# A third column from the on-chip table in layer 0 of a two-layer graph network, and its copy for layer 1 by DMA

## The diff under test

Layer 0 takes three columns of each sixteenth group from `table_t` instead of two. Its 48 chunks of a period are dealt by a table, step by step, as (ScalarE, VectorE): 30 to ScalarE, 18 to VectorE, none in the sixteenth step; before, each engine had one chunk in each of the sixteen steps. `flush` loads one number per group and works out the second. The copy of layer 1's table from `sums` to `table_t` was made by five ScalarE copies spread over the last steps of layer 0; it is now made by two DMAs within SBUF, issued once all messages have been added, and the end of layer 0 waits for them.

```diff
@@ constants
-COLS = (2, 4)
+COLS = (3, 4)
 OWN_FROM = (1, 0)
-KEEP = 5
+KEEP = 2
+DEALT = ((2, 1), (2, 1), (2, 1), (2, 1), (2, 2), (2, 1), (2, 2), (2, 1), (2, 2), (2, 1), (2, 1), (2, 1), (2, 1), (2, 1), (2, 1), (0, 0))
...
-        bases = sb("bases", [1, GROUPS, 2], I32)
-        base_i = bases[:, :, 0]
+        base_i = sb("base_i", [1, GROUPS], I32)
...
-                        dve.tensor_copy(bases[:, :, 1], ahead).then_inc(flag_ok, 1)
...
@@ edge_stages
-            def filler(n):
+            def fillers(k):
 
                 if layer == 0:
-                    return dve if n % 2 == 1 else act
-                return dve if n % 8 in (1, 4, 6) else act
+                    return [act] * DEALT[k][0] + [dve] * DEALT[k][1]
+                return [dve if n % 8 in (1, 4, 6) else act for n in range(k * cols, (k + 1) * cols)]
+
+            def chunks_of(eng):
+
+                by = [e for k in range(PACE) for e in fillers(k)]
+                assert own is None or len(by) == cols * CHUNKS
+                return [n for n in range(len(by)) if by[n] is eng]
+
+            def chunks_at(k):
+
+                before = sum(len(fillers(m)) for m in range(k))
+                return range(before, before + len(fillers(k)))
...
@@ fill
-                for n in range(k % PACE * cols, (k % PACE + 1) * cols):
-                    if filler(n) is not eng:
+                for n in chunks_at(k % PACE):
+                    if n not in chunks_of(eng):
                         continue
-                    c, mine = n // CHUNKS, [o for o in range(cols * CHUNKS) if filler(o) is eng and o // CHUNKS == n // CHUNKS]
+                    c, mine = n // CHUNKS, [o for o in chunks_of(eng) if o // CHUNKS == n // CHUNKS]
...
@@ flush
-                several = 2 if counts is not None else 1
-                places = nc.values_load_multi_w_load_instructions(
-                    bases[0:1, bass.ds(se.item(i, k), 1), 0:several].rearrange("a g t -> a (g t)"), engines=[dve.engine],
-                    min_val=0, max_val=N, skip_runtime_bounds_check_because="the bases are those of nodes or N")[1]
-                first = places[0]
+                first, = nc.values_load_multi_w_load_instructions(
+                    base_i[0:1, bass.ds(se.item(i, k), 1)], engines=[dve.engine], min_val=0, max_val=N,
+                    skip_runtime_bounds_check_because="the bases are those of nodes or N")[1]
                 if counts is not None:
-                    place = nc.s_assert_within(places[1], 0, COUNTS - WINDOW, skip_runtime_bounds_check_because=
+                    moves = (k - READY) // PACE + 1
+                    place = nc.s_assert_within(first - ((i + moves) * GROUP - PAD), 0, COUNTS - WINDOW, skip_runtime_bounds_check_because=
...
@@ node_stages_0
-            def keep_table(n):
-
-                def stage(i, k):
-                    if not is_loop(i) and k == BATCHES - 2:
-                        filled_act, filled_dve = own["kept"]
-                        act.wait_ge(filled_act, (OWN_GROUPS - OWN_FROM[0]) * COLS[0])
-                        act.wait_ge(filled_dve, (OWN_GROUPS - OWN_FROM[0]) * COLS[0])
-                        act.wait_ge(c["init"], BATCHES - 2)
-                        ends = first_node(BATCHES - 2)
+            def keep_table(i, k):
+
+                if not is_loop(i) and k == BATCHES - 2:
+                    filled_act, filled_dve = own["kept"]
+                    act.wait_ge(filled_act, (OWN_GROUPS - OWN_FROM[0]) * COLS[0])
+                    act.wait_ge(filled_dve, (OWN_GROUPS - OWN_FROM[0]) * COLS[0])
+                    act.wait_ge(own["added"], GROUPS)
+                    act.wait_ge(c["init"], BATCHES - 2)
+                    ends = first_node(BATCHES - 2)
+                    for n in range(KEEP):
                         lo, hi = (ends * at // KEEP for at in (n, n + 1))
-                        act.copy(table_t[:, lo:hi], sums[:, lo:hi])
-
-                return stage
+                        act.dma_start(table_t[:, lo:hi], sums[:, lo:hi]).then_inc(c["kept"], 16)
...
@@ ended, of layer 0
+                if keep:
+                    sp.wait_ge(c["kept"], 16 * KEEP)
...
@@ the list of ScalarE's stages
-                        (10, gelu), (13, self_loop)] + ([(10 + n, keep_table(n)) for n in range(KEEP)] if keep else []),
+                        (10, gelu), (13, self_loop)] + ([(HOPS + 1, keep_table)] if keep else []),
```

More of the change, by code:

```diff
@@ L569, in conditions @@
                         dve.wait_ge(small_ev, QUADS + 2)
-                        dve.wait_ge(flag_ok, 6)
+                        dve.wait_ge(flag_ok, 5)
                         dve.tensor_scalar(span_i[:], flags[:, 0:1], float(WINDOW), None, ALU.add).then_inc(flag_ok, 1)
@@ L576, in conditions @@
                                           ).then_inc(flag_ok, 1)
-                        dve.wait_ge(flag_ok, 10)
+                        dve.wait_ge(flag_ok, 9)
                         dve.tensor_scalar(choice[:, 0:1], span_i[:], WINDOW.bit_length() - 1, None,
@@ L580, in conditions @@
                         dve.tensor_tensor(flags[:, 6:7], flags[:, 2:3], flags[:, 3:4], ALU.mult).then_inc(flag_ok, 1)
-                        dve.wait_ge(flag_ok, 12)
+                        dve.wait_ge(flag_ok, 11)
                         dve.tensor_tensor(choice[:, 1:2], flags[:, 6:7], flags[:, 5:6], ALU.mult).then_inc(flag_ok, 1)
@@ L924, in edge_stages @@
                 if own is not None:
-                    own["kept"] = (filled_act, filled_dve)
+                    own["kept"], own["added"] = (filled_act, filled_dve), add_ok
                     stages["act"] = stages["act"] + [(0, lambda i, k: fill(act, i, k))]
@@ L1030, in node_stages_0 @@
                                                "h", "t1", "t2", "s", "x1", "x1_out", "nrm", "ng", "gelu", "u",
-                                               "u_out", "u_t", "init", "zero", "moved")}
+                                               "u_out", "u_t", "init", "zero", "moved", "kept")}
             norm = [normalise(ph, sem, n) for n in range(3)]
```

## What the kernel has to compute

```python
def _L0_gnn_ref(x, edge_index, edge_attr, W_msg, b_msg, W_upd, b_upd, gamma, beta):
    msg_in = jnp.concatenate([x[src], edge_attr], axis=-1)
    msg = jax.nn.relu(msg_in @ W_msg + b_msg)
    summed = jax.ops.segment_sum(msg, dst, num_segments=n)
    mean_msg = summed / jnp.maximum(counts, 1.0)[:, None]
    h = jnp.concatenate([x, mean_msg], axis=-1) @ W_upd + b_upd
    ...
    return jax.nn.relu(h + x)

def _L1_gnn_ref(node_feat, edge_index, ...):
    h = jax.nn.gelu(layer_norm(node_feat, ln1_g, ln1_b), approximate=False)
    hW = h @ W_conv
    agg = jax.ops.segment_sum(hW[src] * coef[:, None], dst, num_segments=N)   # with self loops
    conv_feat = node_feat + agg + b_conv
    ...
    return node_feat + f

x = _layernorm(x + _L0_gnn_ref(x, ...), axis=-1)
x = _layernorm(x + _L1_gnn_ref(x, ...), axis=-1)
```

## Where the time went without the edit

| | before |
|---|---|
| median of 3 runs | 3835.48 us (3832.91 to 3840.51) |
| the profiled execution's own time | 3842.95 us, span 3840.8 us |
| busy, whole span: PE, DVE, ACT, POOL | 67%, 60%, 56%, 73% |
| busy from 500 to 1000 us: PE, DVE, ACT, POOL | 378.39, 336.93, 261.76, 371.84 us |
| busy from 1000 to 1500 us: PE, DVE, ACT, POOL | 377.04, 336.81, 270.62, 365.06 us |
| queue q10 (hardware DMAs) | 104.88 MB, 9.5% of 16 engines' span |

### One profiled run, no edit

How to read it: one execution, slowest core, us unless ns; L and a number is a source line. 1 busy time by engine, 2 the same in 40 slices (tenths; PEclk the granted TensorE clock), 3 DMA queues, 4 the chain that set the end, 5 groups by cost and what they waited for, 6 DMA issues and landing times. The chain is left out here.

```text
span 3840.8 us, 118327 instructions
## 1 busy us (share of the span) xinstructions
PE 2561.4 (67%) x15435; PEld 2305.8 (60%) x15435; DVE 2316.6 (60%) x12843; ACT 2155.6 (56%) x13023; POOL 2785.8 (73%) x2950
## 2 busy tenths in 40 slices
PE   7877877787777777777755566556556556555655
PEld 6777777676676767677744455445445444444544
DVE  5666666666666667666654555555555555555553
ACT  5455555555545555455555656666666665666662
POOL 4777777777777777777737777777777777777774
PEclk9877777778877877778765555556555555655656
DMA  6444444444444444444422222222222222222221
GB/s 217 120 116 118 125 118 115 112 117 128 111 114 116 124 117 113 115 120 122 117 61 57 64 61 61 67 60 61 65 62 61 64 64 61 62 66 61 61 66 41
DMA packets 190978, 353.67 MB, mean 92 GB/s; under 512 B 62195, under 2 KB 70262, under 8 KB 190085
## 3 DMA queue, kind: packets, MB, share of 16 engines
q0 software_dynamic: 94080, 192.86, 19.9%
q10 hardware_dynamic: 58982, 104.88, 9.5%
q1 hardware_dynamic: 37028, 48.43, 3.8%
HBM read 320.27 MB, written 25.66 MB: 90 GB/s over the span
## 5 line engine op out<-in xcount | busy, mean ns | idle before, releaser
L699 POOL DMA_INDIRECT got<-table,both_idx x2908 | 2752.0, 946 | 999.9 <-issue 827.6
L791 ACT COPY both_cols_t<-table_t 128x1 f32 x10624 | 1132.6, 187 | 529.5 <-issue 502.5
L870 PE MATMUL both_window<-both_hot,got 128*128 128x64 f32 x3128 | 688.9, 396 | 763.6 <-issue 461.4
L791 DVE COPY both_cols_t<-table_t 128x1 f32 x7552 | 879.4, 153 | 479.1 <-issue 475.9
L870 PEld LDWEIGHTS both_window<-both_hot,got 128*128 128x128 f32 x3128 | 641.1, 304 | 833.1 <-issue 535.9
L845 PE MATMUL both_ps_p<-wm,both_eaT 128*128 128x128 f32 x3128 | 545.8, 328 | 73.0 <-ACT both_cols_t L791 67.7
L845 PEld LDWEIGHTS both_ps_p<-wm,both_eaT 128*128 128x128 f32 x3128 | 504.2, 242 | 79.4 <-ACT both_cols_t L791 67.9
L913 DVE TENSOR_TENSOR sums<-both_window,sums 128x64 f32 x782 | 175.8, 225 | 593.3 <-issue 299.9
L870 PE MATMUL both_window<-both_hot,both_msg 128*128 128x64 f32 x3128 | 489.8, 311 | 65.6 <-issue 63.3
L870 PEld LDWEIGHTS both_window<-both_hot,both_msg 128*128 128x128 f32 x3128 | 484.9, 236 | 71.7 <-issue 68.8
L824 ACT ACTIVATE both_msg<-both_msg 128x512 f32<-128x512 f32 x391 | 246.3, 630 | 416.3 <-DVE both_msg L898 409.3
(11 more groups left out here) (167 smaller groups left out, 2227.5 us busy)
## 6 DMA issues: line engine op xcount, KB each, us to landing
both_ea<-in_edge_attr ACTq DMA_DIRECT2D x390, 256.0 KB
both_single<-table SPq DMA_DIRECT2D x5888, 0.5 KB
got<-table,both_idx POOLq DMA_INDIRECT x2908
xb<-in_x SPq DMA_DIRECT2D x24, 256.0 KB, 7.3
table<-shared SPq DMA_DIRECT2D x24, 256.0 KB, 4.7
both_xb<-in_x SPq DMA_DIRECT2D x24, 256.0 KB
x_dram<-both_x SPq DMA_DIRECT2D x24, 256.0 KB
table<-both_u SPq DMA_DIRECT2D x24, 256.0 KB
```

The costliest lines, as they stand in the source:

```text
L699: pool.indirect_dma_start(out=got[:, s, j, :], out_offset=None, in_=table, in_offset=bass.IndirectOffsetOnAxis(ap=idx[:, s, j:j + 1], axis ...
L791: copied = act.copy(to, row_of) if eng is act else dve.tensor_copy(to, row_of)
L870: last = pe.matmul(win_sum[k % 2], rows, hot[:, k % 4, j, :], start=(j == 0), stop=(j == J - 1))
```

## Measured

Slower: a run takes 2.1% more time than it did.

The changed kernel takes 3919.27 us (median of four runs, 3912.03 to 3927.12) against 3837.99 us: ratio 1.0214, 95% interval 1.0189 to 1.0238. It is slower by 81 us. The profiled execution is the shortest of the four, 3912.03 us with a span of 3909.6 us, so the two traces lie only 69 us apart.

A forecast was written before the change was run, and what follows sets the result against it. The prediction took GpSimd, issuing the gathers, as nearly setting the pace of layer 0, with layer 1 unchanged. It summed 3835 - 28 + 10 - 4 = 3813 us, with a range of 3792 to 3862 us.

The forecast's parts named there:

- The bound: Layer 0: GpSimd issues the gathers and nearly sets the pace, with only some 46 of 1000 us other waits.
- one gather fewer per period: Layer 0, GpSimd: the third column takes one gather out of each of 23 periods, saving 28 us at most.
- gave back 10 us: Layer 0: 10 us lost because GpSimd waits for ScalarE's index copies and a fuller ScalarE recovers more slowly after node stages.
- The price of a chunk: ScalarE, layer 0: 112 more column copies a period cost 12 us plus address loads; most should fit into 16 us of waits.
- The end of layer 0: End of layer 0: DMAs take an estimated 20 us within 33 us, counted as nothing; removing five ScalarE copies frees about 4.
- The 4 us: End of layer 0: taking out five ScalarE copies of 2.09 us between the last relus frees about 4 of 10.5 us.
- The named rival: Layer 0: ScalarE becomes the bound, 17 us a period against room for 13, giving about 3920 us; slower overall had 0.28.
- half of that loss: The case of ScalarE as layer 0's bound at half its loss: 3875 us, called likelier than about 3920 us.
- TensorE's wait for the filled columns: Layer 0: TensorE's wait, 3 us a period, should go as the sixteenth step has no chunk; not counted in the sum.

## Looking back

### Why the prediction was wrong

**The main cause.** The change is two large effects of opposite sign in layer 0. The third column puts 14 more chunks a period on ScalarE and two on VectorE, and costs about 131 us: with the rest of the change in place, two columns took 3788.7 us and three 3919.3 us. The single load in `flush` gives back 47 us: alone in the kernel before it brought 3832.3 to 3785.5 us. The net loss is 81 us. Of the 131 us, 95 come back when ScalarE's second chunk of each step is made one copy (3824.7 us), so ScalarE's added work is the main cause. 66 of the 95 us come back when the eight copies stay and only the loading of the node numbers into registers goes (3853.4 us): these are the loads' bare gaps, 6.3 us a period, and also the DMA issue and register work behind the chunk, 5.2 us a period, which then ran under the copies. The other 36 us were not taken apart: they hold VectorE's two further chunks, the third column's matmul and add, the dealing, and the 15 short copies that the run with one copy kept.

**The bound: this step failed.** The prediction took GpSimd as nearly setting the pace of layer 0, because it was busy or issuing for 955 of 1000 us, credited one gather fewer per period with 28 us, and gave back 10 us because GpSimd waits for index copies that ScalarE makes. GpSimd's own part came true: its gathers and their issue took 74.8 us of a period before and 73.1 after, 1.6 us less. But its waits for index copies rose from 3.2 to 8.5 us a period (41.1 to 103.4 us of the 1000); 5.2 us in each of 23 periods would be some 120 us, where the prediction had 10. Even in the kernel before GpSimd didn't set the pace alone: with nothing but one register load taken from VectorE's `flush`, its 46 us of waits for others fell to 11 and the kernel became 47 us faster. Only with `flush` improved and two columns does GpSimd set the pace: 801 gathers in 1000 us, 11 us of waits.

There is a quick way to find the bound: the Trainium skill, Perfetto Trace Analysis, section Identifying the Most-Contended Engine, says to judge Vector, Scalar and GpSimd by their occupancy. By it GpSimd leads before, with 737 of 1000 us against 674 and 532. The measurements differ: taking a register load of about 0.25 us per group from VectorE, which is no busy time at all, shortened the kernel by 47 us.

**The price of a chunk: mis-sized.** The prediction put 14 chunks at 12 us of copies a period, left the address loads out of its sum, and let most of it vanish into ScalarE's 16 us of waits for messages. Measured from the two traces, they cost 18.0 us, 1.29 us a chunk. In the kernel before, a chunk cost 0.92 us since its loads ran largely under the relu ahead of it; a second chunk in the same step has its loads bare, 0.33 to 0.83 us in four steps of the trace. ScalarE's waits for messages did shrink, by 10 us a period (207.5 / 12.77 = 16.2 to 75.7 / 12.23 = 6.2), as forecast in kind; that wasn't enough. Fourteen such chunks put alone into the kernel before, with nothing else changed, made it 140 us slower. The bare copies are short but many: the Trainium skill, Perfetto Trace Analysis, section Optimizing Scalar/DVE Operations, gives some 93 ns of overhead per ScalarE instruction on SBUF and about twice that as profiled latency. The trace agrees: a copy of one column shows 187 ns and occupies ScalarE for 307.8 / 2920 = 0.105 us.

**flush: the step that was left out.** The diff takes one of two register loads from VectorE in each of 391 groups, and the prediction said nothing of it. The gap was in the waits all along: 144.8 of 1000 us of VectorE before its add to `sums`, 0.71 us per group, then 0.46. That is 0.25 x 391 = 98 us of VectorE's time, and 47 us of the kernel's: the kernel before with this load alone taken out took 3785.5 us. VectorE has less room than ScalarE even with the better `flush`: dealing 30 of the 48 chunks to it and 18 to ScalarE gave 4223.8 us, against 3919.3 the other way round.

**The end of layer 0.** That the two DMAs which copy layer 1's table would be hidden was right: they landed 12.1 and 21.8 us after issue, close to the estimated 20, ahead of the node work that ends the layer 30 us after. The 4 us that the prediction credited for the five ScalarE copies they replace did not come: the gap between the last gather of one layer and the first of the next went from 49.93 to 49.23 us. With two columns, the DMAs beside the new `flush` took 3788.7 us and the five copies beside it 3785.5 us, so the DMAs bring no gain.

**The other side.** The named rival, ScalarE as the bound with added chunks at 17 us a period and room for 13, came out at about 3920 us, and 3919.3 us was measured. Its mechanism was right and its price was nearly right (18.0 us measured), though the room was less, as the waits gave up only 10 us. Its sum agreed by luck: the third column with its deal lost about 131 us and 47 us of gain from `flush` covered the difference. The prediction called half of that loss likelier, and no row stood behind the halving. TensorE's wait for the filled columns did vanish, as forecast, without a gain that shows.

### What to carry to other kernels

When one engine looks like the bound but waits a few per cent for its partners, price the partners first: here moving work onto them cost more than the lighter "bound" gained. Count an engine's issue gaps (register loads of addresses) as time of that engine, and read them from the waits. Work at data-dependent addresses costs the loads as well as the copies; in this kernel the loads of one chunk in a step hid under the relu, and those of a second didn't. When a diff bundles parts, price each small one too: the one-line load in `flush` was worth more (47 us) than the column was meant to save (28 us).

### What the runs showed of the hardware

- One register load fewer, with the second number worked out instead, shortened the gap before VectorE's add by 0.25 us (0.71 to 0.46 us a group). Loading eight addresses left ScalarE 0.33 to 0.83 us idle where nothing covered it (four steps of the changed kernel).
- With eight copies at fixed addresses in place of a chunk's copies at loaded ones, ScalarE's gap before the next index copy fell from 100.8 to 38.4 us of 1000: the DMA issue between them ran under the copies.
- A copy of eight adjacent columns took ScalarE 192 ns in the run with one copy, a copy of one column 187 ns: at these sizes the count of instructions set the price, not the elements.
- Two DMAs within SBUF of 2869 KB each, issued 0.5 us apart, had both landed after some 22 us, 5.88 MB / 22 us = 267 GB/s, beside the node work and 8 us ahead of the layer's last copy.
